# Reordered attention tail, buffers split differently, and unused matmuls in TensorE's gaps

## The edit

`copy_o` of a sequence's first group no longer waits for the transposes of the sequence before: that group has two slots in turn (`os_of`). The exponentials' buffer has three halves instead of four, the second one shared by all groups. In GpSimd's program the factors of the second layer norm stand ahead of the scatter, and the first layer norm's behind it. In the tail, transposes and logits of the last sequences go to PSUM banks and buffers of their own, the weight rounding and its subtraction move behind the copy of values and behind the normalising of outputs, the last residual is added ahead of the routing of the sequence before, the constants of the table are made earlier, one of the nine padding writes is issued earlier, and the others as soon as the counts are final. `keep_warm(n)` issues 8n products of 128 columns whose results nothing reads, at three places of the tail, and 32 more stand ahead of the experts' first transposes.

```diff
...
-p_all = sb("p", [128, 2, 4, BS], F32)
+p_all = sb("p", [128, 3, 2, BS], F32)
...
+def half(g, q):
+    return g % 2 if q == 0 else 2
...
-os_ = sb("os", [128, NG, S], F32)
+os_ = sb("os", [128, NG + 1, S], F32)
...
+def os_of(g, u):
+    return os_[:, NG if g == 0 and u else g, :]
...
+late_x2t = [os_[:, 2 * u:2 * u + 2, :] for u in range(2)]
...
         keep(LAST)
-        sp.wait_ge(pads_ready, 1)
+        sp.wait_ge(pad_laid, 1)
         sp.dma_start(rows[SPARE:SPARE + ROWS, :].rearrange("(p t) w -> p t w", p=128),
                      padding).then_inc(padded, 16)
+        sp.wait_ge(pads_ready, 1)
         pad(sp, range(0, E, 2))
...
-        def copy_o(n, g):
+        def copy_o(n, g, u):
...
-            act.copy(os_[:, g, :], ps[:, BO_, 0:S]).then_inc(o_read, 1)
...
-        def copy_turned(ready, b, dst, done):
+            act.copy(os_of(g, u), ps[:, BO_, 0:S]).then_inc(o_read, 1)
...
+        def copy_turned(ready, b, dst, done, bank=BM):
...
-            act.copy(dst[:, :, :].rearrange("p c n -> p (c n)"), ps[:, BM, 0:2 * S]).then_inc(done, 1)
+            act.copy(dst[:, :, :].rearrange("p c n -> p (c n)"), ps[:, bank, 0:2 * S]).then_inc(done, 1)
...
                         ln1(2)
-                if d == 2:
-                    if back1:
...
-                        act.wait_ge(turn_o_ps, 2 * b)
-                    copy_o(n - 2, 0)
                 if d == 1 and back2:
                     copy_turned(x2_ps, b - 2, x2t, x2_turned)
-                if d == 0 and back1 or d > 1:
-                    copy_o(n - 1, (d - 1) % NG)
+                if back1 or d > 0:
+                    copy_o(n - 1, (d - 1) % NG, u)
                 if d == 0:
...
-                round_w(b, d)
+                if not (last and d == 3):
+                    round_w(b, d)
...
-        copy_o(NG * B - 1, NG - 1)
+        copy_o(NG * B - 1, NG - 1, LAST % 2)
+        round_w(LAST, NG - 1)
...
-        copy_turned(x2_ps, LAST - 1, x2t, x2_turned)
-        copy_turned(turn_n_ps, LAST, ont, on_turned)
+        copy_turned(x2_ps, LAST - 1, late_x2t[0], x2_turned, BST)
+        copy_turned(turn_n_ps, LAST, ont, on_turned, BK)
...
-        copy_turned(x2_ps, LAST, x2t, x2_turned)
+        copy_turned(x2_ps, LAST, late_x2t[1], x2_turned, BST + 1)
...
+        def lay_base():
+            pool.wait_ge(pv_ps, NG * B)
+            pool.iota(step_i, pattern=[[ROWS, STEPS]], base=0, channel_multiplier=0).then_inc(base_ready, 1)
+            pool.iota(tile_i, pattern=[[1, NTAB]], base=0, channel_multiplier=0).then_inc(base_ready, 1)
+            pool.iota(exp_i, pattern=[[1, E]], base=0, channel_multiplier=0).then_inc(base_ready, 1)
+            pool.iota(part_i, pattern=[[128, RP]], base=0, channel_multiplier=1).then_inc(base_ready, 1)
+            pool.memset(padding, 0.0).then_inc(base_ready, 1)
...
         factors(0, 1, ln2_var, ln2_ready)
+        factors(4, 0, ln1_var, ln1_ready)
         with pool.Fori(1, (LAST - 1) // 2) as k:
             for u in range(2):
-                factors(2 * k + 2 + u, 0, ln1_var, ln1_ready)
+                factors(2 * k - 1 + u, 1, ln2_var, ln2_ready)
                 scatter(k, u)
-                factors(2 * k - 1 + u, 1, ln2_var, ln2_ready)
-        factors(LAST + 1, 0, ln1_var, ln1_ready)
+                factors(2 * k + 3 + u, 0, ln1_var, ln1_ready)
         for b in (LAST - 2, LAST - 1, LAST):
+            if b == LAST:
+                lay_base()
+            factors(b, 1, ln2_var, ln2_ready)
             scatter((b + 1) // 2, (b - 1) % 2)
-            factors(b, 1, ln2_var, ln2_ready)
...
-        pool.wait_ge(pv_ps, NG * B)
-        pool.iota(step_i, pattern=[[ROWS, STEPS]], base=0, channel_multiplier=0)
-        pool.iota(tile_i, pattern=[[1, NTAB]], base=0, channel_multiplier=0)
-        pool.iota(exp_i, pattern=[[1, E]], base=0, channel_multiplier=0)
-        pool.iota(part_i, pattern=[[128, RP]], base=0, channel_multiplier=1)
-        pool.memset(padding, 0.0)
-        pool.drain()
-        pool.nop().then_inc(base_ready, 1)
         scatter(B // 2, (B - 1) % 2)
...
         norm_o(LAST, 0)
-        norm_o(LAST, 1)
+        norm_o(LAST, 1, BQ)
+        split_w(LAST, NG - 1)
         logits(LAST - 1)
         choose(LAST - 1)
+        add_res(LAST, False)
+        ln2_stats()
         gates(LAST - 1, (LAST - 1) % 2)
...
         place(LAST - 1, (LAST - 1) % 2)
-        add_res(LAST, False)
-        ln2_stats()
-        logits(LAST)
-        choose(LAST)
-        gates(LAST, LAST % 2)
-        take_ranks(LAST)
-        place(LAST, LAST % 2)
...
-        def tt(o, a, b, op):
-            dve.tensor_tensor(o, a, b, op)
-            dve.drain()
...
-        dve.wait_ge(base_ready, 1)
...
+        dve.wait_ge(base_ready, 5)
         dve.tensor_copy(part[:, :], part_i[:, :])
...
         dve.drain()
-        dve.tensor_scalar(padding[:, :, D + E], part[:, :], float(NTOK), None, ALU.add)
-        dve.tensor_copy(starts[:, :], count[0:1, :])
-        dve.drain()
-        dve.nop().then_inc(pads_ready, 1)
+        dve.tensor_scalar(padding[:, :, D + E], part[:, :], float(NTOK), None, ALU.add).then_inc(pad_laid, 1)
+        logits(LAST, BSC + 1)
+        choose(LAST)
+        gates(LAST, LAST % 2)
+        take_ranks(LAST, BSC + 1)
+        dve.drain()
+        dve.tensor_copy(starts[:, :], count[0:1, :]).then_inc(pads_ready, 1)
+        place(LAST, LAST % 2)
...
+        def tt(o, a, b, op):
+            dve.tensor_tensor(o, a, b, op)
+            dve.drain()
...
-        def route_logits():
+        def keep_warm(times):
...
+            with pe.Fori(0, times):
+                for _ in range(8):
+                    pe.matmul(ps[:, BO_, 256:384], identb[:, :], identb[:, :], start=True, stop=True)
...
+        def route_logits(src=x2t, bank=BSC):
             for t in range(2):
                 for c in range(DC):
-                    mm = pe.matmul(ps[0:TT, BSC, BS + t * E:BS + (t + 1) * E], x2t[:, c, t * TT:(t + 1) * TT],
+                    mm = pe.matmul(ps[0:TT, bank, BS + t * E:BS + (t + 1) * E], src[:, c, t * TT:(t + 1) * TT],
                                    rw[:, c, :], start=c == 0, stop=c == DC - 1)
...
-        def ranks():
...
-            o = [ps[0:TT if k < 2 else 128, BSC, BR + k * E:BR + (k + 1) * E] for k in range(3)]
+        def ranks(bank=BSC):
...
+            o = [ps[0:TT if k < 2 else 128, bank, BR + k * E:BR + (k + 1) * E] for k in range(3)]
             pe.matmul(o[0], below[:, :], hotb[:, 0, :], start=True, stop=True)
...
         pe.wait_ge(h_done, LAST)
-        turn_o(0)
-        pe.wait_ge(o_normed, 2 * B - 1)
-        turn_o(1)
+        turn_o(0, LAST % 2)
+        turn_o(1, LAST % 2, BQ)
         pe.wait_ge(x2_ready, LAST)
+        turn(pay[(LAST - 1) % 2], x2_ps, BST)
         pe.wait_ge(o_normed, 2 * B)
-        turn(pay[(LAST - 1) % 2], x2_ps)
+        turn(on, turn_n_ps, BK)
         pe.wait_ge(x2_turned, LAST)
-        pe.wait_ge(rank_read, LAST - 1)
-        route_logits()
-        turn(on, turn_n_ps)
+        route_logits(late_x2t[0])
+        pe.wait_ge(on_turned, B)
+        out_proj()
         pe.wait_ge(hot_ready, LAST)
         ranks()
-        pe.wait_ge(on_turned, B)
-        out_proj()
+        keep_warm(5)
         pe.wait_ge(x2_ready, B)
-        pe.wait_ge(h_done, B)
-        turn(pay[LAST % 2], x2_ps)
+        turn(pay[LAST % 2], x2_ps, BST + 1)
         pe.wait_ge(x2_turned, B)
-        pe.wait_ge(rank_read, LAST)
-        route_logits()
+        route_logits(late_x2t[1], BSC + 1)
+        keep_warm(3)
         pe.wait_ge(hot_ready, B)
-        ranks()
+        ranks(BSC + 1)
+        keep_warm(25)
...
 def experts(env):
-    nc, ps, ident, sem = env["nc"], env["ps"], env["ident"], env["sem"]
+    nc, ps, ident, identb, sem = (env[k] for k in ("nc", "ps", "ident", "identb", "sem"))
     acc, rows, out, b2 = (env[k] for k in ("acc", "rows", "out", "b2"))
...
+        for _ in range(32):
+            pe.matmul(ps[:, BY, 0:128], identb[:, :], identb[:, :], start=True, stop=True)
```

More of the change, by code:

```diff
@@ L548, in attention @@
         h_kept = sem("h_kept")
-        base_ready, pads_ready, padded = sem("base_ready"), sem("pads_ready"), sem("padded")
+        base_ready, pad_laid, pads_ready, padded = sem("base_ready"), sem("pad_laid"), sem("pads_ready"), sem("padded")
         ln1_var, ln1_ready, xn_ready, xt_ps, xn_turned = (
@@ L631, in exps @@
                     act.wait_ge(st_ps, 2 * n + q + 1)
-                    act.activation(p[:, g % 2, 2 * q:2 * q + 2, :], ps[0:TT, BST:BST + 2, 0:BS],
+                    act.activation(p[:, half(g, q), :, :], ps[0:TT, BST:BST + 2, 0:BS],
                                    ACT.Exp, scale=SCALE).then_inc(exp_done, 1)
@@ L860, in rows_of_max, with norm_o @@
                                              op1=ALU.subtract).then_inc(max_rows, 1)
-                def norm_o(b, t):
+                def norm_o(b, t, bank=BM):
                     dve.wait_ge(turn_o_ps, 2 * b + t + 1)
```

(33 more changed lines are left out.)

## The program it belongs to

```python
h = _L0_tok_ref(x, ...)                          # (16, 250, 256)

def attention(x):                                # x = layernorm(h)
    c_q, c_kv = x @ W_dq, x @ W_dkv              # rank 64
    Q, K, V = c_q @ W_uq, c_kv @ W_uk, c_kv @ W_uv
    scores = einsum('bhqk', Q, K) / sqrt(16)
    attn = softmax(where(causal, scores, -inf))
    return (attn @ V) @ W_o
h = h + attention(layernorm(h))

def ffn(x):                                      # x = layernorm(h)
    probs = softmax(x @ router_w + router_b)
    topv, topi = top_k(probs, 2)
    gates = sum(one_hot(topi, 8) * topv)
    for e in range(8):
        out = out + gates[..., e:e+1] * (gelu(x @ w1[e] + b1[e]) @ w2[e] + b2[e])
    return out
h = h + ffn(layernorm(h))
```

## Where the time went without the edit

| what | value |
|---|---|
| time, median of 3 runs | 1144.1 us (1143.06 to 1144.33) |
| the profiled execution's own time | 1141.4 us |
| its span in the profile | 1139.4 us |
| TensorE matmul busy | 995.7 us, 87% |
| VectorE, ScalarE, GpSimd busy | 673.1, 539.4, 256.8 us |
| mean granted TensorE clock | 0.935 |
| up product L1581, 256 columns, bf16 | 1872 in 212.2 us busy |
| attention's last scores issue, to the experts' first transposes | 631.05 us to 684.71 us of the span |

### Its profile

How to read it: one execution, slowest core, us unless ns; L and a number is a source line. 1 busy time by engine, 2 the same in 40 slices (tenths; PEclk the granted TensorE clock), 3 DMA queues, 4 the chain that set the end, 5 groups by cost and what they waited for, 6 DMA issues and landing times. The chain is left out here.

```text
span 1139.4 us, 27023 instructions
## 1 busy us (share of the span) xinstructions
PE 995.7 (87%) x8478; PEld 816.5 (72%) x8479; DVE 673.1 (59%) x1802; ACT 539.4 (47%) x1057; POOL 256.8 (23%) x286
## 2 busy tenths in 40 slices
PE   3992699999999999998998519999999999999991
PEld 3881566777777777776776317898998989989981
DVE  3112457878888888886875334555555555555550
ACT  1221367777777777775775213333332333323330
POOL 0002000022222222211222321232332333323322
PEclk9996589999999999998997758999999999999996
DMA  3222011122222222221222242232322323323225
GB/s 41 62 62 80 19 38 48 59 72 85 84 84 82 76 83 76 72 78 49 78 72 75 59 131 83 47 57 38 57 51 44 57 38 57 52 43 57 40 36 162
DMA packets 79168, 73.61 MB, mean 65 GB/s; under 512 B 26780, under 2 KB 70614, under 8 KB 78934
## 3 DMA queue, kind: packets, MB, share of 16 engines
q1 hardware_dynamic: 50806, 52.91, 16.7%
q0 software_dynamic: 19424, 19.01, 9.8%
q10 hardware_dynamic: 8896, 1.15, 0.7%
HBM read 43.08 MB, written 33.98 MB: 68 GB/s over the span
## 5 line engine op out<-in xcount | busy, mean ns | idle before, releaser
L1439 ACT ACTIVATE hg<-ps,b1s 128x256 f32<-128x256 f32 x312 | 122.5, 475 | 277.0 <-PE ps L1581 277.0
L1581 PE MATMUL ps<-xs,ws 128*128 128x256 bf16 x1872 | 212.2, 274 | 0.0
L1596 PE MATMUL ps<-ws,hs 128*128 x1872 | 210.6, 273 | 0.0
L1581 PEld LDWEIGHTS ps<-xs,ws 128*128 x1872 | 183.9, 98 | 22.2 <-issue 0.2
L1596 PEld LDWEIGHTS ps<-ws,hs 128*128 128x128 bf16 x1872 | 183.2, 98 | 20.8
L788 POOL DMA_INDIRECT rows<-pay,slot x64 | 82.1, 1283 | 254.4 <-DVE slot L958 221.4
L1542 POOL DMA_INDIRECT acc<-yt,target x78 | 127.8, 1638 | 48.6 <-issue 48.6
L632 ACT ACTIVATE p<-ps 125x752 f32<-125x752 f32 x128 | 101.9, 796 | 33.0 <-PE ps L1122 31.6
L1483 DVE CAST hs<-hg 128x1024 bf16<-128x1024 f32 x78 | 54.2, 695 | 82.6 <-ACT hg L1439 82.6
L1485 DVE TENSOR_TENSOR hs<-hg,hs 128x1024 bf16<-128x1024 f32 x78 | 95.6, 1226 | 2.7
L648 ACT ACTIVATE qs<-ps 2x500 fp32r<-2x500 f32 x128 | 74.2, 580 | 46.2 <-PE ps L1154 44.9
(11 more groups left out here) (201 smaller groups left out, 1597.5 us busy)
## 6 DMA issues: line engine op xcount, KB each, us to landing
wraw<-in_L_ffn_w SPq DMA_DIRECT2D x128, 128.0 KB
tile_in<-rows SPq DMA_DIRECT2D x39, 272.0 KB, 3.0
h_ln<-acc SPq DMA_DIRECT2D x17, 250.0 KB
acc<-hout SPq DMA_DIRECT2D x16, 250.0 KB
h_new<-acc SPq DMA_DIRECT2D x16, 250.0 KB
acc<-h_new SPq DMA_DIRECT2D x16, 250.0 KB
out<-acc SPq DMA_DIRECT2D x1, 4000.0 KB, 14.3
rows<-p SPq DMA_DIRECT2D x5, 272.0 KB, 5.6
```

Of the source, the lines that this page charges most:

```text
L1439: ins = act.activation(hg[u][:, j, :], hidden(j), ACT.Gelu, bias=b1s[:, bass.ds(e, 1), j])
L1581: mm = pe.matmul(hidden(j), w, xs[u][:, c, xp, :], start=n == 0, stop=n == 3 * DC - 1)
L1596: mm = pe.matmul(ps[:, BY + u, t * D:(t + 1) * D], hs[u][:, j, hp, t * 128:(t + 1) * 128], w, start=j == 0 and hp == 0 and wp == 0, stop=j ...
```

## Forecast, written ahead of the run

TensorE was taken to bound attention and experts, a serial chain the 50 us between. Savings of 5 + 10 + 12 + 2 = 29 us, taken as 26 us for new waits, gave 1118 us, range 1107 to 1131.

## Timing with the edit

The edit saved 2.5% of the run time.

The changed kernel takes 1114.2 us (1112.2 to 1117.6, 4 runs) against 1143.6 us before: the ratio is 0.9749, 95% interval 0.9721 to 0.9777. Timed again on another occasion beside the same old kernel, the ratio was 0.9774 (0.9750 to 0.9798). The profiled execution took 1117.6 us with a span of 1115.7 us, so the two spans differ by 23.7 us.

A forecast was written before the change was run, and what follows sets the result against it.

The forecast's parts named there:

- The second slot for copied values: In the attention loop, removing TensorE's once-per-sequence wait for copied values (15 times, 9.4 us in all) saves 5 us.
- Factors ahead of the scatter: In the loop and last body, moving second layer norm factors ahead saves 10 us, half waits and half low clock.
- the clock's half: Some 5 us saved from the low clock that follows the layer norm waits, where 14.54 us of products ran at 0.61.
- The tail: Behind attention, last residual sum 7 us earlier, another 4 us up to final counts, padding 1 us less: 12 us.
- The 1 us of padding: Between final counts and the experts' start, 15 us kept busy by padding writes stay, less 1 us.
- The unused products: 200 unused products take 11 us inside the 15 us before the experts; they save about 2 us at the experts' start.
- The way to a slower kernel: Sharing the exponentials' second half costs 0.5 us in each of 64 groups, 32 us, for 1150 us; chance of slower 0.03.

## Looking back

### Why the time came out near the forecast, term by term

The forecast was 1118 us in a range of 1107 to 1131, the measurement 1114.2 us. The sum came out near, but three of its terms did not, and the nearness is in part luck: a slot that saved its time in another place than forecast, and a tail that gave more than its terms, made up for two terms that gave nothing.

The main cause of the measured gain is the order of GpSimd's program: the factors of the second layer norm now stand ahead of the scatter and no longer behind it. Put into the old kernel alone, that order took it from 1140.5 to 1130.0 us. With everything else of the change but the old order, the kernel took 1142.6 us, so that nothing was left of the gain. The whole change gave 24 to 29 us in two timings. Timed on the same chip as the order alone, it took 1117.1 us without any unused product and 1114.7 us without the last 200, so 13 to 15 us come from the rest of the change. Of these, about 5 us lie in the attention's first body, where TensorE no longer waits for the copy of values and the clock stays up, and those come under either order. The tail's part is only to be had with the new order: from the 15th residual sum to the experts' block the kernel before took 50.4 us, with the order alone 46.1, with the whole change 37.4, and with the whole change but the old order 54.6 us. The reason is that the new tail adds the last residual ahead of the routing of the sequence before, and under the old order the factors of the last sequence then wait for a scatter that itself waits for that routing.

- *The second slot for copied values was to save 5 us, by a wait that came once per sequence.* This step failed as it was argued. In the steady bodies it saved nothing: the wait of 9.4 us went away, and TensorE, arriving earlier at the transposes of the normalised output, waited 12.3 us there instead of 2.1. Bodies of 30.68 us with the slot and the old order, and of 30.41 us without it and with the new one, show it. What it did save lies in the first body, ahead of the stretch in which the forecast counted waits (from 170 us): 82.7 us before and 78.5 us after from the attention's first projection to the first residual sum, with a wait of 1.12 us and ten microseconds at a granted clock of 0.53 gone. That the total is close to 5 us is luck. No run changed the slot alone; the wait for the copy, named in the trace, is the evidence.
- *Factors ahead of the scatter were to save 10 us in the loop, half of it by the clock.* Size right: the first to the 15th residual sum took 436.6 us before and 426.7 us with this order alone. About 6 us of it is one body in which GpSimd paused for 3.60 us; the rest is 0.3 us in most of the later bodies, 0.6 us in an early one and 1.6 us in the last one. The place of the clock's half was wrong: the forecast took it from the low clock of the last body, and there it stayed (0.50 from 605 to 613 us in the changed kernel). It came in the long body instead, where the clock had fallen to 0.58 (520 to 525 us) and now stays at 1.00.
- *The tail was to give 12 us: the last sum 7 us earlier, the counts another 4, the padding 1.* The first two were larger, 9.6 and 4.8 us, and with the third the tail gave 13.0. The 1 us of padding failed. Counts to experts took 15.0 us before and 16.4 us after. It no longer is the padding that ends the block: SyncE's landed 5.4 us before the end, where before the last one landed at 680.7 us and the block ended at 681.3. The last slots wait until the scatter ahead of them has landed, and then four scatters follow. In the changed kernel's timeline:

```profile
643.77 0.17 DVE L966 CAST slot<-slotf 125x4 int32<-125x4 f32 x1 [2.51 <-DMA rows<-pay,slot]
...
644.84 1.19 POOL L795 DMA_INDIRECT rows<-pay,slot  x1 [3.89 <-DVE slot L966]
...
649.58 1.19 POOL L795 DMA_INDIRECT rows<-pay,slot  x1 [0.30 <-issue]
```

  The last scatter's own instruction ends at 650.8 us, and the experts' block begins at 656.8 us, 6 us later. The Trainium skill, in "Perfetto Trace Analysis", section "DMA Instruction — SWDGE (GPSIMD)", says that the profiled end of such an instruction is the end of generating its descriptors, not of the data's move; the trace agrees, as the last packet of that queue ended at 653.8 us, 3.0 us behind the instruction.
- *The unused products were to save 2 us at the experts' start.* This step failed. Timed on one chip, the kernel took 1117.2 us with all of them and 1117.3 us with none. They did fit into the time to the block's end, as forecast (the 200 took 14.7 us, not 11), and they shorten the last routing by about 1.5 us. But the clock they hold is lost: TensorE stood idle for 2.46 us at the block's end, and the 32 products behind it then ran at 0.50. The second tile's load makes TensorE wait again, for 1.81 us, and the first up products ran at 0.50 as before. The windows of the changed kernel (length, TensorE busy, granted clock, DMA share, GB/s):

```profile
655.00:656.00 1.00, 0.00 (x0) 1.00 0.00 0
656.00:657.00 1.00, 0.16 (x2) 0.89 0.00 0
657.00:658.00 1.00, 1.00 (x12) 0.50 0.05 16
...
662.00:663.00 1.00, 0.02 (x1) 1.00 1.04 432
663.00:664.00 1.00, 0.69 (x5) 0.80 0.95 385
664.00:665.00 1.00, 1.00 (x6) 0.50 0.47 197
```

  The Trainium skill, in "TensorE: Matmul & The Clock Gate", section "HAM oscillation — how this bites in real kernels", describes short bursts of products that start cold because each waits for a DMA; the trace agrees, with a granted clock of 0.80 and then 0.50 in the two microseconds after the second tile's wait.
- *The way to a slower kernel, the shared half of the exponentials' buffer at 0.5 us in each group, did not come.* The body with this buffer and the old order takes 30.68 us, as in the old kernel (30.67).

Not taken apart by a run: which piece of the reordered tail (PSUM banks of its own, the later weight rounding, the earlier residual, the padding) gives how much of the 8.7 us by which it is shorter than with the order alone, whether the slot or the exponentials' buffer counts in the first body, and by which wait the later bodies get 0.27 us shorter under GpSimd's new order.

### What to carry to other kernels

On an engine that works through its program in order, put the small result that the bottleneck waits for ahead of the long issue that nobody waits for; it cost nothing here, and the pause of that engine then fell on what had slack. A wait that goes away is worth only the distance to the next wait behind it, so look at what the same engine does next in the same step; and look at the first pass of a pipeline apart from the steady ones, as the same wait cost over 4 us there, through the clock. Products that keep the clock up were of no use here, where a block's join and the first loads lie between them and the real work.

### What the runs showed of the hardware

- GpSimd paused once between two scatters in the loop for 3.6 to 4.7 us, with no releaser in the profile, in all eight profiles, between 510 and 521 us and always behind the 39th of the 64 scatters. No instruction was loaded then: none of the eight traces has a packet of the instruction queues between 349 and 592 us. What it does there stays open.
- In the changed kernel's profile the granted clock was still shown at 1.00 in the idle time behind the block's end and fell to 0.50 when products were issued again: 1.00 in 655 to 656 us with TensorE idle, 0.50 from 657 us with 12 products in the microsecond.
- The releaser that the profile names for a wait at a block's end can be the join and not an engine: the wait put down to TensorE's sequencer was 5.4 us with all unused products, 6.2 us without the last 200 and 4.8 us without any.
- The experts' block began 3.0 us (2.96 to 3.02) behind the last packet of the scatters' queue in all six profiles of the changed kernel and its versions.
